# Transposing products instead of float32 products with the identity for the reciprocal softmax sums of three attention layers

## The edit

In three `spread` steps the call `pe.matmul` with the block as stationary operand and the float32 identity as moving one becomes `pe.transpose` of the same block with the same identity. Destinations, waits and all other engines' programs stay.

```diff
--- before.py
+++ after.py
@@ -551,7 +551,7 @@
                     for hf in range(SH):
                         at = g % 2 * S + hf * P
                         lhs = rq_wide[:, (hf * NG + g) * 4:(hf * NG + g) * 4 + 4, :].rearrange("p r w -> p (r w)")
-                        mm = pe.matmul(aux[:, at:at + P], lhs, ident[:, :], start=True, stop=True)
+                        mm = pe.transpose(aux[:, at:at + P], lhs, ident[:, :])
                 mm.then_inc(aux_full, 1)
 
             def project(b, par, n):
@@ -1150,8 +1150,8 @@
                 pe.wait_ge(rs_ok, b * NP + (p + 1))
                 bank = claim(b, "spread", p)
                 for hf in range(SH):
-                    mm = pe.matmul(bank[:, hf * P:(hf + 1) * P], rs_wide[:, hf, :, :].rearrange("p e w -> p (e w)"),
-                                   ident[:, :], start=True, stop=True)
+                    mm = pe.transpose(bank[:, hf * P:(hf + 1) * P], rs_wide[:, hf, :, :].rearrange("p e w -> p (e w)"),
+                                      ident[:, :])
                 mm.then_inc(full_ok, 1)
 
             def project(b, par, n):
@@ -1647,7 +1647,7 @@
                     for hf in range(SH):
                         to = g % 2 * S + hf * P
                         lhs = rq_wide[:, (hf * NG + g) * 4:(hf * NG + g) * 4 + 4, :].rearrange("p r w -> p (r w)")
-                        mm = pe.matmul(bank[:, to:to + P], lhs, ident[:, :], start=True, stop=True)
+                        mm = pe.transpose(bank[:, to:to + P], lhs, ident[:, :])
                 mm.then_inc(aux_full, 1)
 
             def project(b):
```

## The computation

```python
# layer 2 (layer 1 is the same without the mask)
q = (inputs_q @ Wq + bq).reshape(b, s_q, H, HD)
k = (inputs_kv @ Wk + bk).reshape(b, s_k, H, HD)
v = (inputs_kv @ Wv + bv).reshape(b, s_k, H, HD)
q = q / jnp.sqrt(jnp.asarray(HD, dtype=q.dtype))
attn = jnp.einsum('bqhd,bkhd->bhqk', q, k)
attn = jnp.where(m, attn, jnp.asarray(-1e+30, dtype=attn.dtype))
attn = jax.nn.softmax(attn, axis=-1)
out = jnp.einsum('bhqk,bkhd->bqhd', attn, v).reshape(b, s_q, H * HD)
return out @ Wo + bo

# self-attention of layer 3
attn = jnp.einsum('bhnd,bhmd->bhnm', q, k) * (1.0 / np.sqrt(DK))
attn = jax.nn.softmax(attn, axis=-1)
y = jnp.einsum('bhnm,bhmd->bhnd', attn, v)
y = y.transpose(0, 2, 1, 3).reshape(b, n, d)
return y @ w_proj
```

## The kernel as it stood

| | |
|---|---|
| median of three runs | 4422.03 us (4413.14 to 4422.65) |
| span of the profiled execution | 4414.0 us |
| TensorE matmuls busy | 4094.1 us (93%) |
| TensorE weight loads busy | 2930.8 us (66%) |
| VectorE busy | 2775.3 us (63%) |
| ScalarE busy | 2799.2 us (63%) |
| GpSimd busy | 825.8 us (19%) |

### Profiler output for the unedited kernel

How to read it: one execution, slowest core, us unless ns; L and a number is a source line. 1 busy time by engine, 2 the same in 40 slices (tenths; PEclk the granted TensorE clock), 3 DMA queues, 4 the chain that set the end, 5 groups by cost and what they waited for, 6 DMA issues and landing times. The chain is left out here.

```text
span 4414.0 us, 76889 instructions
## 1 busy us (share of the span) xinstructions
PE 4094.1 (93%) x26988; PEld 2930.8 (66%) x26988; DVE 2775.3 (63%) x6291; ACT 2799.2 (63%) x4880; POOL 825.8 (19%) x727
## 2 busy tenths in 40 slices
PE   7897999999889999999999999879999999988799
PEld 6664454454467777777777777647888888865467
DVE  7656887788465656556555665465555555548656
ACT  6523676666357666666667676536777777756457
POOL 2100000000000000000000000005777777751200
PEclk9898999999899999999999999999999999989899
DMA  2101433221100000000000000100000000000000
GB/s 74 37 1 34 74 47 47 38 42 22 44 12 1 12 12 1 13 1 12 1 13 2 12 1 1 42 12 12 8 8 8 4 5 1 1 9 1 34 9 8
DMA packets 79720, 79.39 MB, mean 18 GB/s; under 512 B 10372, under 2 KB 72996, under 8 KB 78220
## 3 DMA queue, kind: packets, MB, share of 16 engines
q1 hardware_dynamic: 74860, 67.97, 7.5%
q10 hardware_dynamic: 4464, 6.30, 0.4%
HBM read 51.31 MB, written 4.19 MB: 13 GB/s over the span
## 5 line engine op out<-in xcount | busy, mean ns | idle before, releaser
L2450 POOL TENSOR_TENSOR L3a_p_lo<-L3a_wq,L3a_p_hi 128x512 fp32r<-128x512 f32 (+1 forms) x480 | 621.3, 1305 | 264.7 <-ACT L3a_p_hi L2400 257.0
L1298 DVE CUSTOM_DVE_ANT_0 L2a_sc<-L2a_score,L2a_mask_n 128x804 f32<-128x804 f32 x512 | 499.1, 992 | 104.5 <-issue 77.6
L1201 ACT ACTIVATE L2a_pt<-L2a_ring 128x512 f32<-128x512 f32 x768 | 430.8, 598 | 181.2 <-PE L2a_ring L1087 179.2
L642 ACT ACTIVATE L1a_work<-L1a_ring 128x1024 f32<-128x1024 f32 x416 | 413.1, 1025 | 175.0 <-PE L1a_ring L460 174.4
L763 DVE TENSOR_REDUCE L1a_mx<-L1a_ring 128x2 f32<-128x1024 f32 x384 | 456.9, 1222 | 66.8 <-PE L1a_ring L479 62.8
L1087 PE MATMUL L2a_ring<-L2a_ident,L2a_sc 128*128 128x128 f32 x3072 | 435.4, 279 | 5.9 <-ACT L2a_sc L1186 1.9
L1186 ACT ACTIVATE L2a_sc<-L2a_sc,L2a_nb 128x1608 f32<-128x1608 f32 x256 | 417.3, 1632 | 0.7 <-DVE L2a_nb L1303 0.7
L2538 DVE TENSOR_REDUCE L3a_mx<-L3a_ring 128x1 f32<-128x402 f32 (+2 forms) x640 | 316.5, 538 | 144.5 <-PE L3a_ring L2252 137.0
L1087 PEld LDWEIGHTS L2a_ring<-L2a_ident,L2a_sc 128*128 128x128 f32 x3072 | 341.4, 142 | 80.6 <-issue 42.6
L2399 ACT ACTIVATE L3a_wq<-L3a_ring 128x512 f32<-128x512 f32 (+1 forms) x480 | 283.4, 590 | 160.0 <-PE L3a_ring L2174 102.9
L1102 PE MATMUL L2a_res<-L2a_pt,L2a_v 128*64 128x256 f32 (+1 forms) x3328 | 373.4, 381 | 1.7 <-ACT L2a_pt L1201 1.7
(11 more groups left out here) (749 smaller groups left out, 9085.9 us busy)
## 6 DMA issues: line engine op xcount, KB each, us to landing
L1a_keys<-L1a_k_hi SPq DMA_DIRECT2D x224, 52.0 KB
L1a_cx<-in_ctx SPq DMA_DIRECT2D x8, 768.0 KB
L2a_cx<-in_ctx SPq DMA_DIRECT2D x8, 768.0 KB
L1a_keys<-L1a_k_lo SPq DMA_DIRECT2D x112, 52.0 KB
L0a_cx<-in_ctx SPq DMA_DIRECT2D x16, 320.0 KB, 3.4
L3a_cx<-in_ctx SPq DMA_DIRECT2D x16, 320.0 KB, 3.3
L2a_mask_u<-in_mask SPq DMA_DIRECT2D x16, 200.1 KB, 4.4
L1a_scr_q<-L1a_keys SPq DMA_DIRECT2D x3, 1024.0 KB
```

The costliest lines, as they stand in the source:

```text
L642: act.activation(probs[:, (par * NU + u) % c.PS, :, :], ring[tile][:, :, :], ACT.Exp).then_inc(tile_free[tile], 1)
L1201: ins = act.activation(pt[:, t:t + 4, g // 3, q], bank[:, :].rearrange("p (t q) -> p t q", t=4), ACT.Copy)
L1298: dve.tensor_tensor_reduce(sc[:, two, e, w].rearrange("p (k j) -> p k j", k=2), score[e][:, :, 0:CH], mask_n[:, r % 2, w].rearrange("p (k ...
L2450: pool.tensor_tensor(p_lo[0:r, at % PL, 0:W], probs[0:r, at % 2, 0:W], p_hi[0:r, at % PH, 0:W].bitcast(F32), ALU.subtract).then_inc(part_o ...
```

## Forecast, written ahead of the run

TensorE's single in-order stream was taken to set the pace around the changed products. Counted gains of 6 us in layer 1, 13 in layer 2 and 4 in self-attention sum to 23: 4422 - 23 = 4399 us, between 4387 and 4414.

## Measured

Change in run time: -0.36%.

The changed kernel takes 4404.9 us (median of 6 runs, 4399.44 to 4409.58) against 4422.89 us of the kernel before (6 runs, 4413.14 to 4425.57). The ratio is 0.9964, with a 95% interval of 0.9953 to 0.9974: 18 us less. It lies inside the predicted range. The profiled execution spans 4404.0 us, 10 us less than the one before.

What follows compares the result with a forecast made beforehand.

Steps and rivals of the forecast that it cites:

- A product costs half: All three changed places: a float32 identity product costs 0.22 us, a transpose 0.11 us, so 0.11 us saved on each.
- Layer 1: 6 us forecast: Layer 1's 64 products: 7.0 us of TensorE time saved, 6 counted because the idle share is 6%.
- Layer 2: 13 us forecast: Layer 2's 128 products: 14.1 us of TensorE time saved, 13 counted because TensorE hardly ever idles.
- Self-attention: 4 us forecast: Layer 3 self-attention's 64 products: 7.0 us saved, 4 counted, since part only lengthens waits for VectorE's row maxima.
- The way to a slower kernel: All three stages: lower clock for 3% more of 2311 us costs about 35 us, making 4434 us; slower: chance 0.02.

## Review

### Why the total was near and the split was wrong

The kernel got 18 us faster, 4404.9 instead of 4422.9 us (15 us in a second comparison); 4399 us had been forecast, 23 us less. The main cause is as forecast: a float32 product with the identity is two matmul instructions with two weight loads, and a transposing product of the same 128x128 block is one. A step of four blocks in layer 1 held TensorE for 1.09 us (start at 639.37 us, next at 640.46) and now for 0.59 us (728.39 to 728.98). But that the sum came close is luck: of the 23 us, 13 had been expected in layer 2 and did not come, another 7 us were lost there in a way that had not been forecast, and the gains in layer 1 (11 us) and around the self-attention (5 to 7 us) were larger than the 6 and 4 counted.

**A product costs half.** Right. In layer 1 0.125 us are saved for a block, in layer 2 0.16 us for two; 0.11 us for each had been taken.

**Layer 1: 6 us forecast, about 11 measured.** The direction holds, the term was sized too small. Sixteen layout steps, the products that were changed, stand there. From the first to the last two, which stand together, it takes 553 to 562 us in the seven profiles with the change and 565 to 569 in the four without, means 557.8 and 567.2: 9 us. The fourteen steps in between explain 14 x 0.5 = 7 us of it. From there to the first step of layer 2 another 2 us are gained (161.0 to 161.6 against 163.1 to 163.6 us, without the kernel in which instructions without work were put between the two), and these are the last two steps, which took 5.78 us in the kernel before and 3.86 now. The forecast had taken 0.44 us for a step and held back a seventh for idle time; nothing had to be held back. The remaining 2 us are not explained; at the same granted clock of 0.96 the stage took 569.2 us before and 558.5 in the changed kernel.

**Layer 2: 13 us forecast, none measured.** This is the step that failed. TensorE's busy share of 97% had been read as "what is saved reaches the end". With the change made in layer 2 alone the kernel took 4420.09 against 4420.86 us, ratio 1.0001, and the 51 steps of the layer that neither a loop jump nor the lower clock touches added up to 1251.2 us against 1251.7. The next matmul behind the layout step and the four transposes that follow it, a key product, writes into the bank of the transposes ahead of the step, and must wait for ScalarE's copy of it. In the kernel before that copy ended at 1909.34 us and the matmul started at 1909.39: TensorE's work and the copy ran out together, and TensorE's records, 0.60 us long where the next began 0.41 us after the first, hid that there was nothing left to gain. With the change the trace shows 0.16 us of wait for the copy in its place. When ScalarE copied only half of that bank (part of the probabilities then stale), the matmul started 0.16 us earlier, most pairs of heads took 23.4 instead of 23.6 us, the 51 steps 1242.9 us, and the kernel 4398.3 us. So the copy was the limit. A small part of this may be the freed time of ScalarE itself: a pair gained 0.2 us, the wait was 0.16.

**A cost that was not forecast: 7 us at two loop jumps.** The program of TensorE in layer 2 has a loop with two jumps back. In the kernel before, TensorE stands still for 3.22 and 2.92 us at them; in the changed one for 3.42 and 3.37, and 12 matmul instructions later for another 2.78 and 2.63, recorded as waiting for nothing. From the layout step ahead of a jump to the next one it took 35.3 and 34.0 us instead of 32.0 and 30.5.

What decides is where the loop lies in the program, not what is in it. With the change in layer 2 alone, the same loop took 30.5 and 30.6 us there. With the change in layer 1 alone, and the loop of layer 2 as it was, the stall at the jump grew to 7.90 us and the whole gain of layer 1 was lost: ratio 1.0000. With 92 tiny instructions put ahead of the changed loop, as many as had been taken out ahead of it, the second stall was gone and the two steps took 31.1 and 30.5 us. In the time of the whole kernel, 4403.4 against 4405.5 us, that gain is not shown.

This fits the Trainium skill, Runtime: NRT & Kernel Launch, Instruction fetch mechanics: instructions come in blocks of 16 KiB, fetched ahead in order, and a taken branch to a place outside the window has to fetch its block first. The page of the changed kernel agrees on the size, with 230 packets and 3.77 MB in the instruction queue. Its packets fall on the stalls. These are the rows of that queue for the changed kernel's first stall (1818.8 to 1822.4 us), for its second (1824.7 to 1827.5), and for the long one with the change in layer 1 alone (1827.8 to 1835.8):

```profile
q8 instruction: 1, 0.02, 2.4%
```

```profile
q8 instruction: 1, 0.02, 2.7%
```

```profile
q8 instruction: 2, 0.03, 1.9%
```

(The columns are packets, MB and the share of the time of the 16 DMA engines.) In the changed kernel the stalls begin at 1818.94 and 1824.74 us, and the packets start at 1818.90 and 1824.71. In the long stall, which begins at 1827.88, they start at 1827.85 and 1833.01: there the first instruction behind the jump came only after two blocks. In the kernel before a packet starts 0.06 us ahead of the stall (1833.22), the next one at 1838.45 without a stall. The packets themselves take 1.0 to 1.4 us, and the stalls with one of them 2.6 to 3.4; why so much is not shown. Where in the program the blocks begin was not read, so that the second stall is a boundary moved into that place is argued from the runs and the packets. Transfers of context and mask hardly load the DMA engines in the first stall (9% of their time) and load them for 60% of the second; whether they lengthen a stall was not tested.

**Self-attention: 4 us forecast, 5 to 7 measured.** A step of four blocks shrank from 0.99 to 0.49 us, 7 us for fourteen steps. From the first of these to the last two, which stand together, the stage takes 157.4 us with the change and 162.6 without where the granted clock in it is 0.97, and 160.8 against 164.2 where it is 0.96 to 0.97: 3 to 5 us less. TensorE's idle time there grew from 24.2 to 26.0 us in the first pair and from 24.6 to 28.2 in the second, so part of what is saved does lengthen waits, as forecast: 1.8 and 3.6 us of the 7. From there to the end another 2 us are gained (238.0 to 240.3 against 241.1 to 242.0 us). With the change there alone the kernel took 4414.9 us, 0.9983 with an interval of 0.9969 to 0.9996, so 2 to 14 us.

**The clock did not fall.** The way to a slower kernel had been a lower clock by transposes. It stood at 0.99 in layer 2 in both kernels, and at 0.960 instead of 0.962 over the whole kernel. The Trainium skill says on TensorE: Matmul & The Clock Gate, PE-mode transpose, that the transposing mode does not engage the full clock; a transpose, there of bf16, takes about 275 ns in a kernel by it. The duration agrees (the median of the new ones is 273 ns). A loss of clock is not seen here, where they stand in small groups between other matmuls: layer 2 held 3072 transposes before the change too, and the clock was 0.99.

**What stays open.** By stages the profiled executions give 15 us in layer 1, 2 behind it, -10.5 in layer 2, -3 up to the self-attention, 4.5 in it and 2 behind it, which is their 10 us. Of the -10.5 us 7 are the loop jumps and 4 the clock: three of eight steps of one kind ran at the granted clock 0.93 before and six after, and other kernels with the old products have up to seven. The medians differ by 15 to 18 us. Most of what is missing is the clock too. The profiled execution of the kernel before, 4414.0 us, had a granted clock of 0.962. In 60 further runs of that kernel, the seven at 0.962 have a median of 4414.7 us and the seventeen at 0.960 one of 4420.1; the changed kernel's profile was at 0.960. Its five runs at 0.960 have a median of 4406.0 us, 14 us less than the kernel before at that clock. The parts above add up to 9.5 to 11.5 us of them (11 in layer 1 and behind it, 0.5 in layer 2, 5 to 7 in the self-attention and behind it, less 7 at the jumps); the rest is open, and so is why the clock differs between executions of one kernel.

### What to carry to other kernels

A busy share of 97% doesn't say that time saved on TensorE reaches the end: look behind the instruction to be shortened for the next one that takes over a buffer, and compare its start with the end of the copy that frees it. Here they were 0.05 us apart, and shortening TensorE's work alone gained nothing; with a shorter copy the gain came. More banks or another order were not tried. And in a program with loops any removed instruction moves all later ones: look at the steps with the jump after each change, since some us can come or go there that have nothing to do with the change itself.

### What the runs showed of the hardware

- A loop jump of TensorE in layer 2 costs 2.9 to 3.6 us of standstill even where it goes well, and 7.5 and 7.9 us with the same loop moved in the program by a change ahead of it. After it the matmuls run for a while at half the clock (granted 0.50 from 1837 to 1842 us in the kernel before): a pair of score products starts every 0.34 us instead of 0.18.
- An instruction without work that counts on a semaphore holds TensorE for 0.13 to 0.17 us; 92 instructions of tiny float32 products (46 matmuls and their weight loads) took 1.3 us:

```profile
1223.89 1.29 PE L1034 MATMUL L2a_res<-L2a_ident 128*2 128x1 f32 x46 [1.14 <-PEq L2634]
```

- Two executions of the same code differ by up to 4 us in a stage of 570 us, and by up to 27 us over the kernel (4397.08 to 4423.75 in 12 runs of the changed one). The time follows the granted clock: the fastest of the 12 had 0.965 and the slowest 0.955.
